# Root steps of the routing stage as two-tensor operations, and half of the low weight halves on VectorE

## The chip, the core and the metric

The kernel runs on one core of one Trainium2 chip. Five engines take part: TensorE (PE in the profile, its weight loads PEld), VectorE (DVE), ScalarE (ACT), GpSimd (POOL) and SyncE, which only issues transfers (SP). Each engine works through its own list of instructions in order and waits on semaphores for the others. The metric is the device time of one execution in microseconds (us); the time of a kernel is the median of its runs.

## What is computed

Four layers on `x` of 4 x 1024 rows of 256 numbers, with a context of 77 rows per batch:

```python
x = x + L0_xattn(layernorm(x), ctx)          # attention over the 77 context rows
x = x + L0_ffn(layernorm(x))                 # 8 experts of width 1024, 2 picked per row
x = x + L1_xattn(ctx, ctx, layernorm(x))     # attention with its own projections
x = x + L1_ffn(layernorm(x))                 # quantised rows and ternary weights

def _layernorm(x, eps=1e-05):
    m, v = mean(x), var(x)
    return (x - m) / sqrt(v + eps)
...
logits = xf @ w_router; probs = softmax(logits)
topk_w, topk_idx = top_k(probs, 2)
h = gelu(einsum('te,ieh->tih', xf, w1) + b1)
out = einsum('tih,ihe->tie', h, w2) + b2     # weighted by the picks and summed
```

## The kernel before, in words

There are two stages. The **routing stage** (0 to 207 us) does the first attention, the second layernorm, the router, and writes every row to the place in the buffer `sent` that its two experts read. Beside that it loads the expert weights and splits each into a high half in 16 bits and a low half (the rest). The **expert stage** (from 207 us on) runs 37 blocks of 256 rows through the experts on TensorE, with the last two layers woven between.

The routing stage takes its 4096 rows in eight parts of 512 and runs twelve periods. In period n every engine does one step of several parts at once, in an order written out by hand in a loop on each engine; the table `AT1` says which part a step takes in period n.

- VectorE, in period n: the statistics of part n-2 behind the first attention (`stats2`) and of part n of the input (`stats1`), the maxima of the scores (`max1`), then `rstds`: the reciprocal square roots of both variances by a guess in integers and three Newton steps, fourteen small instructions on 4 or 8 numbers per partition, nearly each waiting for the one ahead. Its end raises `roots`, called R below (R7 for period 7). Behind it: `places` (the slots of part n-4, raises `placed`), `low_rows` (a 128x1024 subtraction), `low_half` of weight piece 4n, `gate_max` (its end releases the exponentials of the router on ScalarE), the picks, and `x1`.
- GpSimd, in period n: `numbered`, then `send` of part n-4 (eight indirect transfers, from `placed` of VectorE on), then `low_half` of the pieces 4n+1, 4n+2 and 4n+3: `hi` and the loaded piece in, `lo` out, a 128x1024 subtraction each. Periods 0 to 3 have low halves alone, 4 to 7 have both, 8 to 11 have sends alone.
- ScalarE: `rows_cast` (waits for the sends of an earlier part to land), the high halves of four pieces, the exponentials, `norm1` (waits for `roots`), `gate_exps`, `norm2`.
- SyncE, in period n: store of a finished part, load of the next part of x (waits for `norm2`), then four pieces of weights into the four `stage` buffers, each once the low half of the piece that stood there is made (`low_done`).

Three buffers hold parts of x, so the load of part n+1 in period n waits for `norm2` of part n-2, which is done in the same period. Pieces 4n and 4n+1 are of w1 (`w1l`), 4n+2 and 4n+3 of w2 (`w2l`).

Of the kernel before, what the change touches and what calls it, by code (L numbers as in the profile page):

```python
# [19 lines left out]
ALU = mybir.AluOpType  # L20
# [5 lines left out]
I32 = mybir.dt.int32  # L26
# [3 lines left out]
P = 128  # L30
# [5 lines left out]
ST, TJ = 2, 4  # L36
# [29 lines left out]
LN_EPS = 1e-5  # L66
# [27 lines left out]
def build(nc, x, ctx_in, w0, b0, wr, w1, b1, w2, b2, wk, wv, bv, wq, bq, wo, bo, wg, wu, wd, out):  # L94
# [7 lines left out]
    with ExitStack() as keep:  # L102
        def sb(name, shape, dt, stack=keep):
            return stack.enter_context(nc.sbuf_tensor(name, shape, dt))

        def sem(name):
            return keep.enter_context(nc.semaphore(name))
# [12 lines left out]
        ones = sb("ones", [P, P], F32)  # L120
        iota8 = sb("iota8", [P, E], F32)
        magic = sb("magic", [P, 1], F32)
        unmagic = sb("unmagic", [P, 1], F32)
        ones16 = sb("ones16", [2, P], F16)
        wr_sb = sb("wr_sb", [P, KD, E], F32)
# [61 lines left out]
        mv = sb("mv", [P, 2, TJ, 2], F32, s1)  # L187
        nt = sb("nt", [P, 5, 2, TJ], F32, s1)
# [70 lines left out]
        consts_made, pool_order, vec_order = sem("consts_made"), sem("pool_order"), sem("vec_order")  # L259
# [39 lines left out]
        def part_at(n, stage_name):  # L299

            u = n - AT1[stage_name]
            return u if 0 <= u < PARTS else None
# [73 lines left out]
        def stage_piece(q):  # L376

            return q // 4, q % 4 // 2, q % 2

        def weight_at(q):  # L380

            e, which, half = stage_piece(q)
            if which == 0:
                return slice(e * KD + half, e * KD + half + 1)
            return slice(e * KH + half * (KH // 2), e * KH + (half + 1) * (KH // 2))

        def staged(q):
            k = 1 if stage_piece(q)[1] == 0 else KH // 2
            return stage[q % STAGES][:].rearrange("p (k c) -> p k c", k=k)
# [198 lines left out]
        def _(pool):  # L588
            g = nc.gpsimd
# [4 lines left out]
            g.memset(onesb[:], 1.0)  # L594
            g.memset(ones16[:], 1.0)
            g.memset(magic[:], MAGIC)
            g.memset(unmagic[:], -MAGIC)
            g.memset(snap[:, 0, :], 0.0)
            g.memset(xn1[:, :, D - 1:D], 1.0)
# [17 lines left out]
            def low_half(q):  # L617

                which = stage_piece(q)[1]
                hi, lo = ((w1h, w1l), (w2h, w2l))[which]  # L620
                pool.wait_ge(high_done[q % STAGES], q // STAGES + 1)
                g.tensor_tensor(lo[:, weight_at(q), :], staged(q), hi[:, weight_at(q), :], ALU.subtract)\  # L622
                 .then_inc(low_done[q % STAGES], 1)

            def numbered(u):

                s = u % 2
                if u >= 2:
                    pool.wait_ge(rows_sent[s], 16 * TJ * TOP * (u // 2))
                o.did(g.iota(tail_ids(rows[s][:]), [[P, TJ], [0, 1]], base=u * TJ * P, channel_multiplier=1))  # L630
                o.clear()

            def send(u):

                s = u % 2
                pool.wait_ge(placed, u + 1)
                pool.wait_ge(rows_low, u + 1)
                for n in range(TJ * TOP):
                    g.indirect_dma_start(sent, bass.IndirectOffsetOnAxis(x_slot[s][:, n:n + 1], 0),  # L639
                                         rows[s][:, n // TOP, :], None).then_inc(rows_sent[s], 16)  # L640

            o.clear()
            for n in range(PERIODS):
                more, u = part_at(n, "halves"), part_at(n, "send")
                if u is not None:
                    numbered(u)
                    send(u)
                if more is not None:
                    for q in range(1, 4):
                        low_half(4 * more + q)  # L650

            o = Order(pool, pool_order3)
# [396 lines left out]
        def _(dve):  # L1049
            v = nc.vector  # L1050
# [5 lines left out]
            def step(instruction):  # L1056
                o.did(instruction)
                o.sync()

            def part_stats(src, which_):  # L1060

                for j in range(TJ):
                    last = v.bn_stats(stat[:, j, :], src[:, j, :])  # L1063
                step(last)
                for j in range(TJ):
                    last = v.bn_aggr(mv[:, which_, j, :], stat[:, j, :])
                step(last)

            def stats1(u):
                dve.wait_ge(x_in[u % XA], 16 * (u // XA) + 16)  # L1070
                part_stats(xa[u % XA], 0)

            def stats2(u):
                dve.wait_ge(x1_made, u + 1)
                part_stats(xa[u % XA], 1)

            def rstds(n):

                one, two = part_at(n, "stats1"), part_at(n, "stats2")
                if one is None and two is None:  # L1080
                    return
                if one:
                    dve.wait_ge(ln1, one)
                if two:
                    dve.wait_ge(ln2, two)
                of = slice(0 if one is not None else 1, 2 if two is not None else 1)
                ve, y, minus_half, t, off = (nt[:, i, of, :] for i in range(5))
                step(v.tensor_scalar(ve, mv[:, of, :, 1], LN_EPS, None, ALU.add))  # L1088
                v.tensor_scalar(minus_half, ve, -0.5, None, ALU.mult)
                step(v.tensor_scalar(t.bitcast(I32), ve.bitcast(I32), 1, None, ALU.logical_shift_right))  # L1090
                step(v.tensor_scalar(y.bitcast(I32), t.bitcast(I32), -1.0, float(0x5F3759DF), ALU.mult, ALU.add))
                for _ in range(3):
                    step(v.tensor_tensor(t, y, y, ALU.mult))  # L1093
                    step(v.tensor_tensor(t, t, minus_half, ALU.mult))  # L1094
                    step(v.scalar_tensor_tensor(y, t, 1.5, y, ALU.add, ALU.mult))  # L1095
                v.scalar_tensor_tensor(off, mv[:, of, :, 0], -1.0, y, ALU.mult, ALU.mult).then_inc(roots, 1)

            def max1(u):
                dve.wait_ge(score_mm, u + 1)
                neg_max(nmax, by_tile(score1_ps, M), score_max)  # L1100
# [18 lines left out]
            def low_half(q):  # L1119

                which = stage_piece(q)[1]
                hi, lo = ((w1h, w1l), (w2h, w2l))[which]
                dve.wait_ge(high_done[q % STAGES], q // STAGES + 1)
                v.tensor_tensor(lo[:, weight_at(q), :], staged(q), hi[:, weight_at(q), :], ALU.subtract)\  # L1124
                 .then_inc(low_done[q % STAGES], 1)
# [36 lines left out]
            def places(u):  # L1162

                s = u % 2
                dve.wait_ge(rank_mm, u + 1)
                step(v.tensor_tensor(prod[:].rearrange("p (j k) e -> p j k e", k=TOP),
                                     hot[s][:].rearrange("p (j k) e -> p j k e", k=TOP),
                                     rank_ps.unsqueeze(2).to_broadcast([P, TJ, TOP, E]), ALU.mult))
                step(v.tensor_reduce(rk2[:], prod[:], AX.X, ALU.add))
                v.scalar_tensor_tensor(x_slot[s][:], ex2[s][:], float(REGION), rk2[:], ALU.mult, ALU.add)\  # L1170
                 .then_inc(placed, 1)
# [6 lines left out]
                v.tensor_copy(w[:, :, D - 1:D], bcols[:, column:column + KD].unsqueeze(2)).then_inc(ready, 1)  # L1178

            stats1(0)  # L1180
            rstds(0)
            dve.wait_ge(setup_mm, 3)
            dve.wait_ge(setup_out, 2)
# [15 lines left out]
            for n in range(PERIODS):  # L1199
                if part_at(n, "stats2") is not None:  # L1200
                    stats2(part_at(n, "stats2"))
                if n and part_at(n, "stats1") is not None:
                    stats1(part_at(n, "stats1"))
                if part_at(n, "max1") is not None:
                    max1(part_at(n, "max1"))
                if n:
                    rstds(n)
                if part_at(n, "places") is not None:
                    places(part_at(n, "places"))
                if part_at(n, "low_rows") is not None:  # L1210
                    low_rows(part_at(n, "low_rows"))
                if part_at(n, "halves") is not None:
                    low_half(4 * part_at(n, "halves"))
                if part_at(n, "gate_max") is not None:
                    gate_max(part_at(n, "gate_max"))
                if part_at(n, "picks") is not None:
                    picked_experts(part_at(n, "picks"))
                if part_at(n, "x1") is not None:
                    x1(part_at(n, "x1"))
                o.clear()  # L1220
# [162 lines left out]
            for n in range(NBLK):  # L1383
                t, more = tile_at(n - TILE0 - 1), n + 1 < NBLK
# [510 lines left out]
```

## Time and profile before

| | |
|---|---|
| three runs | 814.89, 816.22, 816.55 us; median 816.22 |
| the profiled execution | 813.51 us, its span 811.7 us |
| PE, PEld | 704.5 us (87%), 565.7 us (70%) |
| DVE, ACT, POOL | 567.1 us (70%), 513.4 us (63%), 360.0 us (44%) |
| mean granted TensorE clock | 0.882 |

The busy shares are means over both stages. In the expert stage TensorE is busy nearly all the time; in the routing stage no engine is, and what counts there is which wait ends last in each period. A row of the chain of waits gives the start, the length and the work that the end of the span hung on; a row of the timeline gives start, length, engine, line and operation of one instruction (or of several merged, with their count), and in brackets the idle time ahead of it and who ended that. An instruction that is held while it runs shows this as length, not as idle time.

### The profile page before, as it was taken

To read this page: it belongs to the slowest core of one execution; us is meant where nothing else is said; L and a number is where in the kernel's file an instruction comes from. 1 tells how busy PE (TensorE), PEld (TensorE's weight loads), DVE (VectorE), ACT (ScalarE), POOL (GpSimd) and SP (SyncE) were. 2 spreads that over 40 slices of the span, in tenths; PEclk is the share of its full clock that TensorE was granted. 3 is DMA by queue.
4 is the path that set the end of the run, shared out by engine and by line. 5 is a ranking of instruction groups with operands and counts; after the bars stand their busy time and mean duration, and the time that the engine had idled before them with its cause. 6 is when DMAs were issued, how large, how long until landed. Compare 5 with 4: busy or idle time off the path is not lost.

```text
span 811.7 us, 18208 instructions
## 1 busy us (share of the span) xinstructions
PE 704.5 (87%) x5190; PEld 565.7 (70%) x5240; DVE 567.1 (70%) x1663; ACT 513.4 (63%) x992; POOL 360.0 (44%) x644
## 2 busy tenths in 40 slices
PE   5688757852799999999999999999999999998665
PEld 3557646742688888888788887877887887885322
DVE  3769888774466644455778688688778778776884
ACT  4677666531344533545778777777877877875865
POOL 1543777767232223445453453543544544535310
PEclk9895565555899999999999999999999999999767
DMA  7646566322567956324343543543443444434223
GB/s 252 196 148 209 175 211 210 131 99 101 149 168 200 209 92 108 53 42 72 55 72 75 87 76 64 91 76 71 82 74 74 80 74 77 76 47 72 60 64 80
DMA packets 154575, 88.31 MB, mean 109 GB/s; under 512 B 104925, under 2 KB 149616, under 8 KB 154482
## 3 DMA queue, kind: packets, MB, share of 16 engines
q1 hardware_dynamic: 139889, 67.95, 33.7%
q0 software_dynamic: 14304, 18.92, 13.7%
q8 instruction: 50, 0.82, 0.4%
q14 instruction: 44, 0.35, 0.2%
q10 hardware_dynamic: 288, 0.27, 0.1%
HBM read 33.50 MB, written 31.32 MB: 80 GB/s over the span
## 4 chain that ended last, share of the span: by engine, by line
PE 66%; DVE 15%; ACT 5%; issue 5%; DMA 4%; POOL 4%; SPq 1%; ACTq 0%; DVEq 0%; POOLq 0%
PE ps L1484 64%; DMA xa<-in_x 3%; DVE nt L1088 2%; PE ps L1487 2%; DVE stat L1063 2%; POOL x_rows L667 1%; DVE hm L1346 1%; ACT xn L731 1%; POOL sent L639 1%; DVE rows L1117 1%; DVE nt L1094 1%; DVE w1l L1124 1%; DMA stage<-in_L_ffn_w 1%; DVE nt L1093 1%; DVE nt L1095 1%
## 5 line engine op out<-in xcount | busy, mean ns | idle before, releaser
L667 POOL DMA_INDIRECT x_rows<-by,meta x78 | 125.3, 1606 | 281.5 <-ACT by L860 255.7
L1484 PE MATMUL ps<-bxT,w1h 128*128 128x256 f16 x1248 | 208.2, 274 | 8.2 <-issue 8.2
L1484 PE MATMUL ps<-w2h,hidh 128*128 x624 | 171.3, 274 | 0.0
L1484 PE MATMUL ps<-w2h,hidl 128*128 x624 | 171.0, 274 | 0.0
L1484 PE MATMUL ps<-w2l,hidh 128*128 x624 | 171.0, 274 | 0.0
L1484 PE MATMUL ps<-bxT,w1l 128*128 128x256 f16 x624 | 170.9, 274 | 0.0
L849 ACT ACTIVATE hid<-ps,bcols 128x256 f32<-128x256 f32 x312 | 127.1, 468 | 49.8 <-PE ps L1484 47.5
L1260 DVE CAST hidh<-hid 128x512 f16<-128x512 f32 x156 | 69.3, 444 | 104.7 <-ACT hid L849 56.0
L1484 PEld LDWEIGHTS ps<-bxT,w1h 128*128 x1248 | 120.8, 98 | 30.0 <-issue 8.3
L1262 DVE TENSOR_TENSOR hidl<-hid,hidh 128x512 f16<-128x512 f32 x156 | 108.0, 692 | 5.4
L639 POOL DMA_INDIRECT sent<-rows,x_slot x64 | 66.7, 1042 | 40.9 <-DVE x_slot L1170 22.1
L1484 PEld LDWEIGHTS ps<-w2h,hidh 128*128 128x128 f16 x624 | 61.9, 99 | 12.7
L1484 PEld LDWEIGHTS ps<-w2l,hidh 128*128 128x128 f16 x624 | 61.2, 98 | 8.1
L1484 PEld LDWEIGHTS ps<-bxT,w1l 128*128 x624 | 61.3, 98 | 7.5
L1484 PEld LDWEIGHTS ps<-w2h,hidl 128*128 128x128 f16 x624 | 61.2, 98 | 7.4
L860 ACT ACTIVATE by<-ps,meta 128x256 f32<-128x256 f32 x78 | 32.3, 463 | 44.7 <-PE ps L1484 44.7
L1487 PE MATMUL ps<-ident,xn 128*128 128x128 f32 x192 | 36.9, 347 | 20.3 <-ACT xn L721 11.2
L897 ACT ACTIVATE xn<-xe_all,nt 128x255 f32<-128x255 f32 (+1 forms) x64 | 34.9, 592 | 30.6 <-POOL nt L679 29.7
L1484 PE MATMUL ps<-wuT,xqT 128*128 128x512 bf16 x126 | 39.9, 402 | 14.8 <-DVE w1h L1338 8.3
L674 POOL TENSOR_TENSOR nt<-nt 128x2 f32<-128x2 f32 x96 | 40.2, 419 | 22.0 <-DVE nt L1276 16.9
L1487 PEld LDWEIGHTS ps<-ident,xn 128*128 128x128 f32 x192 | 29.6, 181 | 28.1 <-ACT xn L721 13.6
L622 POOL TENSOR_TENSOR w2l<-stage,w2h 128x1024 f16<-128x1024 f32 x16 | 33.8, 2126 | 24.5 <-ACT w2h L712 24.5
(201 smaller groups left out, 1310.3 us busy)
## 6 DMA issues: line engine op xcount, KB each, us to landing
stage<-in_L_ffn_w SPq DMA_DIRECT2D x32, 512.0 KB, 5.3
xa<-in_x SPq DMA_DIRECT2D x8, 512.0 KB, 5.0
x_rows<-xa SPq DMA_DIRECT2D x8, 512.0 KB, 6.3
xe_all<-x_rows SPq DMA_DIRECT2D x16, 256.0 KB, 2.9
out<-xe_all SPq DMA_DIRECT2D x16, 256.0 KB, 2.4
sent<-zrow SPq DMA_DIRECT2D x9, 265.0 KB
xe_all<-in_L_ffn_w_gate SPq DMA_DIRECT2D x4, 512.0 KB, 5.4
xe_all<-in_L_ffn_w_up SPq DMA_DIRECT2D x4, 512.0 KB, 5.4
```

Of the source, the lines that this page charges most:

```text
L622: g.tensor_tensor(lo[:, weight_at(q), :], staged(q), hi[:, weight_at(q), :], ALU.subtract)\
L639: g.indirect_dma_start(sent, bass.IndirectOffsetOnAxis(x_slot[s][:, n:n + 1], 0), rows[s][:, n // TOP, :], None).then_inc(rows_sent[s], 16)
L667: g.indirect_dma_start(x1_rows, bass.IndirectOffsetOnAxis(tail_ids(meta[n % 2][:], U32)[:, h, :], 0), by[:, h, :], None, compute_op=ALU.ad ...
L674: step(g.tensor_tensor(t, y, y, ALU.mult))
L849: last = a.activation(hid[nth % 2][:, c, :], ps[:, nth % 3, c * BLK:(c + 1) * BLK], ACT.Gelu_apprx_tanh, bias=bcols[:, bass.ds(e * KH + (3 ...
L860: last = a.activation(by[:, h, :], by_ps[:, h, :], ACT.Copy, scale=tail_f32(meta[n % 2][:])[:, h, bass.ds(e, 1)])
L897: last = a.activation(dst[:, j, 0:width], src[:, j, 0:width], ACT.Identity, bias=numbers[:, 4, j:j + 1], scale=numbers[:, 1, j:j + 1])
L1063: last = v.bn_stats(stat[:, j, :], src[:, j, :])
L1260: o.did(v.tensor_copy(hidh[:, c, :], hid[nth % 2][:]))
L1262: v.tensor_tensor(hidl[:, c, :], hid[nth % 2][:], hidh[:, c, :], ALU.subtract).then_inc(hid_split, 1)
L1484: return nc.tensor.matmul(out_, lhsT, rhs, start=first, stop=last)
L1487: return nc.tensor.matmul(out_, in_, identity, start=True, stop=True, is_transpose=True)
```

## The change

`rstds` loses its four `tensor_scalar` instructions. Three `scalar_tensor_tensor` instructions stand there instead: each takes the same number in its scalar place and a second tensor that is one column spread over the shape, of ones, of zeros (`nothing`) or of the integer guess (`guess`). `minus_half` is gone; the factor -0.5 goes into the first instruction of each Newton step, which so becomes a `scalar_tensor_tensor` as well. So `rstds` has 13 instructions, all of them with two tensors from SBUF. GpSimd fills the two new columns at the start, and VectorE waits for the constants ahead of the first `rstds`.

`low_half` of piece 4n+1 moves from GpSimd to VectorE, behind that of piece 4n.

```diff
+        nothing = sb("nothing", [P, 1], I32)
+        guess = sb("guess", [P, 1], I32)
...
                 if more is not None:
-                    for q in range(1, 4):
+                    for q in range(2, 4):
                         low_half(4 * more + q)
...
-                ve, y, minus_half, t, off = (nt[:, i, of, :] for i in range(5))
-                step(v.tensor_scalar(ve, mv[:, of, :, 1], LN_EPS, None, ALU.add))
-                v.tensor_scalar(minus_half, ve, -0.5, None, ALU.mult)
-                step(v.tensor_scalar(t.bitcast(I32), ve.bitcast(I32), 1, None, ALU.logical_shift_right))
-                step(v.tensor_scalar(y.bitcast(I32), t.bitcast(I32), -1.0, float(0x5F3759DF), ALU.mult, ALU.add))
+                ve, y, t, off = (nt[:, i, of, :] for i in (0, 1, 3, 4))
+                shape = [P, of.stop - of.start, TJ]
+                step(v.scalar_tensor_tensor(ve, mv[:, of, :, 1], LN_EPS, ones[:, 0:1].unsqueeze(2).to_broadcast(shape),
+                                            ALU.add, ALU.mult))
+                step(v.scalar_tensor_tensor(t.bitcast(I32), ve.bitcast(I32), 1, nothing[:, 0:1].unsqueeze(2).to_broadcast(shape),
+                                            ALU.logical_shift_right, ALU.bitwise_or))
+                step(v.scalar_tensor_tensor(y.bitcast(I32), t.bitcast(I32), -1.0, guess[:, 0:1].unsqueeze(2).to_broadcast(shape),
+                                            ALU.mult, ALU.add))
                 for _ in range(3):
-                    step(v.tensor_tensor(t, y, y, ALU.mult))
-                    step(v.tensor_tensor(t, t, minus_half, ALU.mult))
+                    step(v.scalar_tensor_tensor(t, y, -0.5, y, ALU.mult, ALU.mult))
+                    step(v.tensor_tensor(t, t, ve, ALU.mult))
                     step(v.scalar_tensor_tensor(y, t, 1.5, y, ALU.add, ALU.mult))
...
             stats1(0)
+            dve.wait_ge(consts_made, 1)
             rstds(0)
...
                     low_half(4 * part_at(n, "halves"))
+                    low_half(4 * part_at(n, "halves") + 1)
```

GpSimd, in the periods that have sends and low halves (`sent<-rows,x_slot` is a send, `w1l` and `w2l` are low halves), before:

```order
L639 DMA sent<-rows,x_slot 35072x530 x8
L622 TENSOR_TENSOR w1l<-stage,w1h 128x1024
L622 TENSOR_TENSOR w2l<-stage,w2h 128x1024 x2
L630 IOTA rows 128x4
L90 ISA
L639 DMA sent<-rows,x_slot 35072x530 x8
L622 TENSOR_TENSOR w1l<-stage,w1h 128x1024
L622 TENSOR_TENSOR w2l<-stage,w2h 128x1024 x2
```

and the same place of the changed kernel:

```order
L643 DMA sent<-rows,x_slot 35072x530 x8
L626 TENSOR_TENSOR w2l<-stage,w2h 128x1024 x2
L634 IOTA rows 128x4
L90 ISA
L643 DMA sent<-rows,x_slot 35072x530 x8
L626 TENSOR_TENSOR w2l<-stage,w2h 128x1024 x2
```

Between two rounds of sends stand two low halves in place of three.

VectorE, from the end of `max1` into `rstds` of a middle period (`nt` holds the numbers of the roots, `mv` the means and variances), before:

```order
L1054 TENSOR_REDUCE nmax<-ps 128x4
L1088 TENSOR_SCALAR nt<-mv 128x8
L1089 TENSOR_SCALAR nt<-nt 128x8
L1090 TENSOR_SCALAR nt<-nt 128x8
L1091 TENSOR_SCALAR nt<-nt 128x8
L1093 TENSOR_TENSOR nt<-nt 128x8
L1094 TENSOR_TENSOR nt<-nt 128x8
L1095 SCALAR_TENSOR_TENSOR nt<-nt 128x8
```

and now, from the same place:

```order
L1058 TENSOR_REDUCE nmax<-ps 128x4
L1093 SCALAR_TENSOR_TENSOR nt<-mv,ones 128x8
L1095 SCALAR_TENSOR_TENSOR nt<-nt,nothing 128x8
L1097 SCALAR_TENSOR_TENSOR nt<-nt,guess 128x8
L1100 SCALAR_TENSOR_TENSOR nt<-nt 128x8
L1101 TENSOR_TENSOR nt<-nt 128x8
L1102 SCALAR_TENSOR_TENSOR nt<-nt 128x8
```

Four one-tensor instructions have become three two-tensor ones. VectorE further on in the same period, before:

```order
L1166 TENSOR_TENSOR prod<-hot,ps 128x64
L1169 TENSOR_REDUCE rk<-prod 128x8
L1170 SCALAR_TENSOR_TENSOR x_slot<-ex,rk 128x8
L1117 TENSOR_TENSOR rows<-xn,rows 128x4x256
L1124 TENSOR_TENSOR w1l<-stage,w1h 128x1024
L1129 TENSOR_REDUCE gmax<-ps 128x4
L1130 TENSOR_TENSOR glog<-ps,gmax 128x32
```

and now:

```order
L1173 TENSOR_TENSOR prod<-hot,ps 128x64
L1176 TENSOR_REDUCE rk<-prod 128x8
L1177 SCALAR_TENSOR_TENSOR x_slot<-ex,rk 128x8
L1124 TENSOR_TENSOR rows<-xn,rows 128x4x256
L1131 TENSOR_TENSOR w1l<-stage,w1h 128x1024 x2
L1136 TENSOR_REDUCE gmax<-ps 128x4
L1137 TENSOR_TENSOR glog<-ps,gmax 128x32
```

A second low half of the same shape stands ahead of `gate_max`.

## Rows read from the trace of the kernel before

**Rows 1.** The page's chain that ended last: its shares by line.

```profile
PE ps L1484 64%; DMA xa<-in_x 3%; DVE nt L1088 2%; PE ps L1487 2%; DVE stat L1063 2%; POOL x_rows L667 1%; DVE hm L1346 1%; ACT xn L731 1%; POOL sent L639 1%; DVE rows L1117 1%; DVE nt L1094 1%; DVE w1l L1124 1%; DMA stage<-in_L_ffn_w 1%; DVE nt L1093 1%; DVE nt L1095 1%
```

**Rows 2.** The chain in order of time: start, length, work.

```profile
96.17 3.83 DVE nt L1088
...
156.85 4.14 DVE nt L1088
```

**Rows 3.** Timeline of GpSimd, from the sends of period 7 to those of period 8.

```profile
143.97 1.73 POOL L639 DMA_INDIRECT sent<-rows,x_slot  x1 [3.30 <-DVE x_slot L1170]
146.01 0.97 POOL L639 DMA_INDIRECT sent<-rows,x_slot  x1 [0.30 <-issue]
...
153.67 0.97 POOL L639 DMA_INDIRECT sent<-rows,x_slot  x1 [0.30 <-issue]
154.66 2.13 POOL L622 TENSOR_TENSOR w1l<-stage,w1h 128x1024 f16<-128x1024 f32 x1
156.74 4.20 POOL L622 TENSOR_TENSOR w2l<-stage,w2h 128x1024 f16<-128x1024 f32 x2
...
164.29 1.73 POOL L639 DMA_INDIRECT sent<-rows,x_slot  x1 [3.26 <-DVE x_slot L1170]
```

**Rows 4.** Timeline of VectorE, end of the roots of period 6 and period 7.

```profile
122.59 0.17 DVE L1096 SCALAR_TENSOR_TENSOR nt<-mv,nt 128x8 f32<-128x8 f32 x1
...
136.70 3.92 DVE L1088 TENSOR_SCALAR nt<-mv 128x8 f32<-128x8 f32 x1
...
140.65 0.17 DVE L1089 TENSOR_SCALAR nt<-nt 128x8 f32<-128x8 f32 x1
140.73 0.16 DVE L1090 TENSOR_SCALAR nt<-nt 128x8 int32<-128x8 int32 x1
...
142.94 0.17 DVE L1096 SCALAR_TENSOR_TENSOR nt<-mv,nt 128x8 f32<-128x8 f32 x1
...
143.61 1.22 DVE L1117 TENSOR_TENSOR rows<-xn,rows 128x1024 f16<-128x1024 f32 x1
144.75 1.22 DVE L1124 TENSOR_TENSOR w1l<-stage,w1h 128x1024 f16<-128x1024 f32 x1
145.88 0.18 DVE L1129 TENSOR_REDUCE gmax<-ps 128x4 f32<-128x32 f32 x1
```

**Rows 5.** Timelines of GpSimd and VectorE in period 3.

```profile
62.39 2.12 POOL L622 TENSOR_TENSOR w1l<-stage,w1h 128x1024 f16<-128x1024 f32 x1 [3.60 <-ACT w1h L712]
```

```profile
62.47 2.07 DVE L1094 TENSOR_TENSOR nt<-nt 128x8 f32<-128x8 f32 x1
```

**Rows 6.** Timelines in period 9: low rows on VectorE, second send on GpSimd.

```profile
177.83 1.23 DVE L1117 TENSOR_TENSOR rows<-xn,rows 128x1024 f16<-128x1024 f32 x1 [0.99 <-ACT rows L768]
```

```profile
178.42 1.48 POOL L639 DMA_INDIRECT sent<-rows,x_slot  x1 [0.30 <-issue]
```

**Rows 7.** Timeline of all engines: the way from the router to the next load of x.

```profile
129.67 0.37 SPq L417 DMA_DIRECT2D xa<-in_x  x1
...
134.46 1.41 DVE L1063 BATCH_NORM_STATS2 stat<-xa 128x6 f32<-128x256 f32 x4 [0.38 <-DMA xa<-in_x]
...
146.32 0.23 ACT L772 ACTIVATE pe_<-glog 128x32 f32<-128x32 f32 x1 [1.11 <-DVE glog L1130]
```

**Rows 8.** Periods 0 to 2: VectorE's first low half, then the chain of waits.

```profile
19.79 1.23 DVE L1124 TENSOR_TENSOR w1l<-stage,w1h 128x1024 f16<-128x1024 f32 x1 [3.98 <-ACT w1h L712]
```

```profile
20.79 2.24 POOL w1l L622
23.04 4.47 DMA stage<-in_L_ffn_w
...
28.49 1.32 ACT pr L752 x8
...
44.80 6.40 PE ps L1484 x24
```

**Rows 9.** Busy time by stretch; the clock is the third number from the end.

```profile
33.16:57.06 23.90, 20.66 (x108) 14.46 (x108) 14.23 (x45) 17.60 (x34) 8.87 (x5) 1.00 0.39 119
```

More of the change, by code:

```diff
@@ L596, in _ @@
             g.memset(magic[:], MAGIC)
+            g.memset(nothing[:], 0)
+            g.memset(guess[:], 0x5F3759DF)
             g.memset(unmagic[:], -MAGIC)
```

## The prediction

> **What bounds the kernel now.** I first read the chain that ended last. Nearly two thirds of it is TensorE's matmul line [rows 1], and nearly all of that is the expert stage, which the diff doesn't touch. So the question is when that stage may begin, and the change lies wholly ahead of it. Of the routing stage the chain shows one instruction that has no business there: the first root step, a tensor_scalar on 8 numbers per partition, 3.83 us long in period 5 and 4.14 us in period 8 [rows 2], with periods 6 and 7 between them alike, four in all. The step behind it, of the same kind and size, takes 0.17 us [rows 4]. So I laid the timelines of VectorE and GpSimd side by side. The long step of period 7 ends at 136.70 + 3.92 = 140.62, and the next runs at 140.65 [rows 4]; in period 8 the chain's piece ends at 156.85 + 4.14 = 160.99, where GpSimd's two w2l subtractions end, 156.74 + 4.20 = 160.94 [rows 2, 3]. The small step is held while GpSimd makes low halves, and through both of them.
>
> That closes a loop: roots end on VectorE, places, eight sends on GpSimd, three low halves, which hold the next roots. From send to send it is 164.29 - 143.97 = 20.32 us: sends 10.67 (to 153.67 + 0.97), gap 0.02, low halves 6.28 (154.66 to 160.94), and 3.35 for the rest of the roots, the places and the start of the send [rows 3]. The loop is turned four times, from period 4 to period 8. The other way round a period has room: A, the point at which VectorE comes to the first root step, lies at 136.70, 13.94 us behind the end of the roots before (122.59 + 0.17, R6), and the step then waits almost 4 us [rows 4].
>
> **The change, part by part.** *One low half less on GpSimd.* It takes 6.28 - 4.20 = 2.08 us out of the loop [rows 3]. After it the sends are followed by the w2l pair alone.
>
> *The first root steps.* Are the new ones still held? No row shows a scalar_tensor_tensor with two SBUF tensors meeting a low half. The bounds are nothing, and the whole rest of the pair. The nearest row is a tensor_tensor with two SBUF tensors in period 3: begun at 62.47, 0.08 us behind a low half, it took 2.07 us and ended with it [rows 5]. I take held, as that row is. Then the gain is not that the step escapes the low halves, it is that the low halves end sooner. The Trainium skill (SBUF — State Buffer, section "Who interferes with whom") speaks against this half of the change too: a VectorE instruction with two SBUF inputs contends with a GpSimd instruction that reads SBUF, and the one that comes second waits to the end. By that rule the sum is the one below; if a row of the changed kernel went against it, it is rival C.
>
> *One step fewer.* The removed minus_half costs the distance of L1089 to L1090, 0.08 us [rows 4]; the other steps cost what they cost before, since kinds and sizes are near the same. The two memsets and the added wait for constants lie at the start, long before the first roots, beside the first load: nothing.
>
> *One low half more on VectorE.* Low rows, low half and the maximum behind them start at 143.61, 144.75 and 145.88 [rows 4], so a second low half costs 1.14 us. Behind it stand gate_max and all that follows on VectorE; ScalarE waits for glog (1.11 us idle ahead of the exponentials) and then goes on to norm2, the load of x and the next part's statistics, which waited 0.38 us for that load [rows 7]. So A moves to R + 13.94 + 1.14 = R + 15.08. It has cover: the end of the w2l pair lies at R + 0.86 (143.97 - 143.11) + 10.67 + 0.02 + 4.20 = R + 15.75, if the sends take what they take now. Only 0.67 us of cover is left, and all of the 1.14 would show were that gone.
>
> *The second low half beside the sends.* The first send of a period takes 1.73 us against 0.97 of the others; it starts 0.36 us behind the low rows' start and ends at 145.70, which is 0.87 us behind their end at 144.83 [rows 3, 4]. That this is no matter of being first shows in period 9, where the second send is the long one: 1.48 us, begun at 178.42 beside low rows that end at 179.06, ended 0.84 us later [rows 6]. So a send that begins beside a big two-tensor subtraction waits for its end. Today the second send starts at 146.01, just as the low half ends (145.97). The second low half would run from 145.88 to 147.10, so the second send is held to 147.10 and ends 0.87 us behind, at 147.97 in place of 146.98: 1.0 us more in the loop. The bounds are 0 (not held) and 2.2 us (both low halves held through, 2 x 1.14); I take 1.0. With it the cover of the line before is 1.67 us.
>
> The skill's same section says that a tensor_tensor takes only the read side of the shared pair and infers that making a DMA's descriptors needs the write side, so that it would not stall a send. The rows of periods 7 and 9 go against that; by the rule alone the 1.0 us would not be there, which is rival B.
>
> *The way into the loop.* In period 0 the load of piece 5 waits for the low half of piece 1: now GpSimd's, which ends at 20.79 + 2.24 = 23.03, then a landing of 4.47 us, the exponentials at 28.49, and on to TensorE's long piece at 44.80 [rows 8]. On VectorE it would end at 19.79 + 1.23 + 1.14 = 22.16: 0.87 us earlier, and what follows moves along. In period 3 the hold of 2.07 us goes, since the low half that made it is GpSimd's w1l [rows 5]: 2.07 - 0.17 = 1.9. Against that stand 1.14 us of a second low half in period 3 ahead of gate_max; and 0.08 is saved. Sum: -0.87 - 1.9 - 0.08 + 1.14 = -1.7 us. Holds in periods 1 and 2 change too, but there TensorE is late anyway (6.40 us in one piece). I give this sum -0.9 to -3.0.
>
> **The sum.** A turn becomes 20.32 - 2.08 - 0.08 + 1.0 = 19.16 us; four turns give 4 x -1.16 = -4.6, and the way in -1.7: -6.3 us. Behind period 8 no engine has low halves to make, so the gain is carried to the start of the expert stage and to the end. The profiled execution took 813.51 us for a span of 811.7; the median of the runs is 2.7 us above it. I take the difference off the median: 816.22 - 6.3 = **809.9 us**, with its own range 807.4 (way in -3.0, send 0.7) to 811.5 (-0.9 and 1.2).
>
> **The rivals.** *B, the second send is not held.* The loop saves 1.0 more in each of four turns: -10.3 us, 805.9. A at R + 15.08 is still ahead of the pair's end at R + 15.75. Against it: rows 3 and 6.
>
> *C, the new scalar_tensor_tensor steps slip past the low halves.* Then four steps run free, and the first tensor_tensor, the fifth, is the one held; 0.8 us less stands behind the release in each turn: -6.3 - 3.2 = -9.5 us, 806.7. Against it: the held tensor_tensor of rows 5, which has as many SBUF inputs.
>
> *D, the sends are held through both low halves.* The turn is 20.32 - 2.16 + 2.2 = 20.36, so nothing is gained in the loop and only the way in is left: 814.7, within the noise. For it: GpSimd has to find a gap between two subtractions that stand back to back; against it: today's first send finds one, at 144.83, ahead of the low half.
>
> *E, the load of x becomes the late one.* Piece 4n+5 no longer waits for GpSimd, so its 512 KB follow the load of x at once. If they share its time, the statistics come late by up to a piece's landing, 4.47 us [rows 8]. It decides from 1.67 us of lateness on; at 4.47 a turn grows by 4.47 - 1.67 = 2.8, so four turns give 4 x (2.8 - 1.16) = +6.6, with the way in +4.9: 821.1, slower. Against it: the load of x is issued ahead of the pieces (129.67) and piece 4n+4 follows it directly already.
>
> *F, TensorE's clock.* From 33.16 to 57.06 the granted clock was 1.00, the upper level (2.4 GHz), with 20.66 us of matmul work in 23.90 [rows 9]. If work that begins some 0.9 us sooner finds the lower level (1.2 GHz) there, the 6.40 us of the chain's piece [rows 8] double, and with the shorter ones about it some 9 us are lost: 819.
>
> **How the numbers follow.** Forecast 0.48, B 0.14, C 0.13, D 0.11, E 0.07, F 0.07. The likeliest is 809.9. From 805.2 to 814.8 lie the forecast, B, C and D; outside lie F, most of E, and B and C where the way in gives more. A measurement of this kernel can tell about 0.2% (1.6 us) from no change. Faster by more: the forecast, B, C, half of D and some of E, 0.82. Within: the other half of D and some of E, 0.08. Slower: F and what is left of E, 0.10.
>
> **What would show it.** GpSimd has two low halves of 4.2 us together between sends, and send to send is near 19.2 us. VectorE's first root step in periods 5 to 8 is still long, near 1.7 us (C: 0.17 us there, a long tensor_tensor behind). The second send in periods 4 to 7 is near 2 us (B: 0.97; D: the first one near 4). The roots of period 8 end near 157 in place of 163.4. The statistics of x idle for the load by more than 1.7 us: E. The clock between 33 and 57 us below 1: F. The prediction is wrong if the time goes elsewhere than into this loop.

## The result and the profile after

The changed kernel took 808.33 us (median of four runs, 808.14 to 808.73), the kernel before 815.56 us (median of four, the profiled execution among them). The ratio is 0.9919, with a 95% interval of 0.9904 to 0.9934: about 0.8% faster. The profiled execution took 808.26 us for a span of 806.5; against the one of before that is 5.2 us less, in span as in time, while the medians stand 7.2 us apart. The profiled execution of before was the fastest of its runs.

The page of the changed kernel, its busy times by engine (us, share of the span, instructions) and the shares of the chain that ended last, beside [rows 1]:

```profile
PE 701.5 (87%) x5240; PEld 562.0 (70%) x5240; DVE 560.2 (69%) x1661; ACT 512.8 (64%) x992; POOL 347.4 (43%) x638
...
PE ps L1493 65%; POOL sent L643 3%; PE ps L1496 2%; DMA sent<-rows,x_slot 2%; DVE stat L1067 2%; POOL x_rows L671 1%; DMA xa<-in_x 1%; DVE hm L1355 1%; ACT xn L725 1%; DVE xa L1116 1%; ACT w1h L716 1%; ACT pr L756 1%; DMA stage<-in_L_ffn_w 1%; DVE w1l L1131 1%; DVE nt L1093 1%
```

VectorE made eight more big subtractions, one in each of periods 0 to 7, and yet was busy for 6.9 us less (567.1 before): much of its time before had been small steps that were held. The first root step fell from 2% of the chain (L1088) to 1% (L1093). The sends rose from 1% to 3%, and new in the chain is their landing at 2%.

GpSimd's timeline over two turns, to be read against [rows 3]:

```profile
120.64 1.73 POOL L643 DMA_INDIRECT sent<-rows,x_slot  x1 [3.22 <-DVE x_slot L1177]
122.67 1.94 POOL L643 DMA_INDIRECT sent<-rows,x_slot  x1 [0.30 <-issue]
...
132.29 4.21 POOL L626 TENSOR_TENSOR w2l<-stage,w2h 128x1024 f16<-128x1024 f32 x2
...
139.80 1.73 POOL L643 DMA_INDIRECT sent<-rows,x_slot  x1 [3.21 <-DVE x_slot L1177]
141.84 1.94 POOL L643 DMA_INDIRECT sent<-rows,x_slot  x1 [0.30 <-issue]
...
158.92 1.73 POOL L643 DMA_INDIRECT sent<-rows,x_slot  x1 [3.16 <-DVE x_slot L1177]
```

From first send to first send it is 139.80 - 120.64 = 19.16 and 158.92 - 139.80 = 19.12 us; the two turns ahead took 19.14 and 19.11. The second send has grown from 0.97 to 1.94 us, and the sends are followed by two low half subtractions instead of three.

VectorE's timeline in the first of these turns, and the same step in the next, to be read against [rows 4]:

```profile
116.29 1.08 DVE L1093 SCALAR_TENSOR_TENSOR nt<-mv,ones 128x8 f32<-128x8 f32 x1
117.40 0.17 DVE L1095 SCALAR_TENSOR_TENSOR nt<-nt,nothing 128x8 int32<-128x8 int32 x1
...
120.28 1.22 DVE L1124 TENSOR_TENSOR rows<-xn,rows 128x1024 f16<-128x1024 f32 x1
121.41 2.35 DVE L1131 TENSOR_TENSOR w1l<-stage,w1h 128x1024 f16<-128x1024 f32 x2
...
135.27 1.27 DVE L1093 SCALAR_TENSOR_TENSOR nt<-mv,ones 128x8 f32<-128x8 f32 x1
```

The first root step is still held: 1.08 and 1.27 us here, 1.97 in period 5 and 2.72 in period 8, where it took 3.83 to 4.14 before [rows 2, 4]. The second send, begun at 122.67, ends at 124.61, which is 0.85 us behind the end of the two low halves (121.41 + 2.35 = 123.76).

The chain of waits on either side of these turns (start, length, work):

```profile
93.03 5.78 DMA sent<-rows,x_slot
...
131.30 5.83 DMA sent<-rows,x_slot
...
138.18 1.99 ACT w1h L716 x2
```

The chain now runs through the landing of a period's last send, 5.8 us from that send's start. ScalarE's cast waits for it (5.37 us idle ahead of 98.90, 5.01 ahead of 137.21), and behind the cast stand two high halves, the exponentials, `norm1`, TensorE, `x1` and the statistics, up to the first root step. That way begins at the sends of one period and ends in the roots two periods later. The chain is followed back from what let the first root step begin; that the step is then held by GpSimd shows only as its length, so nearly all of its 1.08 to 2.72 us is room that is still left on this way.

The experiments below were timed in two series, each beside runs of the kernel before on the same chip (median 814.0 us of 13 runs, 813.9 of 7). The first four tell the parts of the change apart, the others follow the new way through the landing.

### The profile page after: what moved, and what is told of

The parts are those of the page before. It is cut to its first block, busy times and chain, and to the rows that moved or that the text cites. A ratio compares the mean times of both kernels' runs of the same rounds, so it can differ in the third digit from the quotient of the medians.

```text
span 806.5 us, 18251 instructions
## 1 busy us (share of the span) xinstructions
PE 701.5 (87%) x5240; PEld 562.0 (70%) x5240; DVE 560.2 (69%) x1661; ACT 512.8 (64%) x992; POOL 347.4 (43%) x638
## 4 chain that ended last, share of the span: by engine, by line
PE 67%; DVE 13%; POOL 5%; issue 5%; ACT 5%; DMA 4%; SPq 1%; ACTq 0%; DVEq 0%; POOLq 0%
PE ps L1493 65%; POOL sent L643 3%; PE ps L1496 2%; DMA sent<-rows,x_slot 2%; DVE stat L1067 2%; POOL x_rows L671 1%; DMA xa<-in_x 1%; DVE hm L1355 1%; ACT xn L725 1%; DVE xa L1116 1%; ACT w1h L716 1%; ACT pr L756 1%; DMA stage<-in_L_ffn_w 1%; DVE w1l L1131 1%; DVE nt L1093 1%
## 5 line engine op out<-in xcount | busy, mean ns | idle before, releaser
L643 POOL DMA_INDIRECT sent<-rows,x_slot x64 | 70.4, 1100 | 40.2 <-DVE x_slot L1177 21.4
```

## Experiment 1: only the new root steps

The changed kernel with its low halves put back:

```diff
-                    for q in range(2, 4):
+                    for q in range(1, 4):
                         low_half(4 * more + q)
...
                     low_half(4 * part_at(n, "halves"))
-                    low_half(4 * part_at(n, "halves") + 1)
```

> The new root steps alone; the low halves lie as in the kernel before (one on VectorE, three on GpSimd). My theory: a step with two SBUF tensors is held by a low half just as the tensor_scalar was, so the first step of the roots in periods 5 to 8 is still near 3.9 us long, a turn of the loop from send to send stays at 20.2 to 20.3 us, and the time moves by the removed step alone, under 0.1 us a period: ratio 0.998 to 1.000. Rival: four steps slip past and the first tensor_tensor is held in their place, which leaves 0.8 us less behind the release in four turns, 3.2 us: ratio 0.996, with turns of 19.5 us.

Measured: 813.29 us, ratio 0.9992 (0.9982 to 1.0001). VectorE's timeline, the one held step of period 3 and the first two root steps of period 6, then GpSimd's beside the latter:

```profile
61.82 1.98 DVE L1102 SCALAR_TENSOR_TENSOR nt<-nt 128x8 f32<-128x8 f32 x1
...
114.97 4.12 DVE L1093 SCALAR_TENSOR_TENSOR nt<-mv,ones 128x8 f32<-128x8 f32 x1
119.13 0.17 DVE L1095 SCALAR_TENSOR_TENSOR nt<-nt,nothing 128x8 int32<-128x8 int32 x1
```

```profile
114.85 4.21 POOL L626 TENSOR_TENSOR w2l<-stage,w2h 128x1024 f16<-128x1024 f32 x2
```

The new form is held as the old one was: from 114.97 to 119.09, and GpSimd's pair ends at 119.06. In period 3 it is a later step, of the same kind, that a low half holds (1.98 us). Rival C, which let these steps slip past, falls. The turns took 20.41, 20.19, 20.28 and 20.22 us, about 0.1 less than before (81.46 us for the four), which is the step saved. The root half of the change gives nothing that the runs can tell from no change.

## Experiment 2: only the moved low half

The kernel before, root steps untouched, with the other half of the change:

```diff
-                    for q in range(1, 4):
+                    for q in range(2, 4):
                         low_half(4 * more + q)
...
                     low_half(4 * part_at(n, "halves"))
+                    low_half(4 * part_at(n, "halves") + 1)
```

> The low half of piece 4n+1 on VectorE, with the root steps of the kernel before. My theory: this is the whole gain. Two low halves between the sends, a turn of 19.2 us, the first step, a tensor_scalar, held to the end of the pair: ratio 0.991 to 0.993, within 0.5 us of the changed kernel. Rival: both halves of the change are needed (a tensor_scalar waits where the new steps find a gap between two low halves): ratio 0.994 to 0.996, turns near 20.

Measured: 807.62 us, ratio 0.9925 (0.9908 to 0.9942), against 0.9919 (0.9904 to 0.9934) for the whole change. VectorE's and GpSimd's timelines:

```profile
113.87 1.55 DVE L1088 TENSOR_SCALAR nt<-mv 128x8 f32<-128x8 f32 x1
```

```profile
118.78 1.73 POOL L639 DMA_INDIRECT sent<-rows,x_slot  x1 [3.32 <-DVE x_slot L1170]
120.81 1.94 POOL L639 DMA_INDIRECT sent<-rows,x_slot  x1 [0.31 <-issue]
...
138.03 1.73 POOL L639 DMA_INDIRECT sent<-rows,x_slot  x1 [3.31 <-DVE x_slot L1170]
```

The old tensor_scalar is held for the shorter rest of GpSimd's pair (1.55 us), the second send takes the same 1.94 us, and the turn is 19.25. So the gain is that of the moved low half, and a hold becomes shorter because GpSimd's work beside it ends earlier, not because the held instruction has another form.

## Experiment 3: one more subtraction beside the sends

To price the disputed 1.0 us of the second send by itself: the kernel before, with a subtraction of 128x640 into a buffer that nobody reads, on VectorE ahead of its low half. GpSimd keeps all it had.

```diff
+        unused = sb("unused", [P, 1, 640], F16, s1)
...
+            def extra(q):
+                dve.wait_ge(high_done[q % STAGES], q // STAGES + 1)
+                o.did(v.tensor_tensor(unused[:], staged(q)[:, :, 0:640], w1h[:, weight_at(q), 0:640], ALU.subtract))
...
+                    extra(4 * part_at(n, "halves"))
                     low_half(4 * part_at(n, "halves"))
```

> The kernel before with one more two-tensor subtraction on VectorE, 128x640 into a tile that nobody reads, ahead of its low half; nothing else is changed and no work is left out. It costs VectorE some 0.74 us a period and moves the low half under the second send. My theory (a send that begins beside a big two-tensor subtraction waits for its end): the second send of periods 4 to 7 grows from 0.97 to near 1.6 us, a turn from 20.3 to 20.9 us, and with 0.74 us ahead of the loop in period 3 the time grows by 3.2 us: ratio 1.004. Rival (sends are not held, the long first send has another cause): the second send stays at 0.97 us, the 0.74 us in periods 4 to 7 hide under the hold of 3.9 us, and only 0.7 us are added: ratio 1.001.

Measured: 818.08 us, ratio 1.0046 (1.0029 to 1.0063). GpSimd's and VectorE's timelines at the same place:

```profile
126.73 1.73 POOL L640 DMA_INDIRECT sent<-rows,x_slot  x1 [3.31 <-DVE x_slot L1175]
128.76 1.54 POOL L640 DMA_INDIRECT sent<-rows,x_slot  x1 [0.30 <-issue]
...
147.64 1.73 POOL L640 DMA_INDIRECT sent<-rows,x_slot  x1 [3.30 <-DVE x_slot L1175]
```

```profile
127.50 0.82 DVE L1130 TENSOR_TENSOR unused<-stage,w1h 128x640 f16<-128x640 f32 x1
128.24 1.22 DVE L1125 TENSOR_TENSOR w1l<-stage,w1h 128x1024 f16<-128x1024 f32 x1
```

The second send, 0.97 us before [rows 3], is 1.54 here and 1.94 with a whole low half more. It ends at 130.30, 0.84 us behind the last subtraction (128.24 + 1.22 = 129.46). The turn grew by just this: it took 147.64 - 126.73 = 20.91 us, the same turn of the kernel before 143.97 - 123.62 = 20.35, and 20.35 + 0.57 = 20.92. Rival B falls: a subtraction on VectorE lengthens the loop through the send, although no instruction waits on a semaphore for it. The four turns took 2.1 us more (168.53 - 84.98 = 83.55 against 81.46), half of the 4.1 us lost; the rest lies ahead of them, since the first send comes at 84.98 (82.83 before). That is more than the 0.74 us expected there, and TensorE's clock rose late in this execution too (last section).

The Trainium skill (SBUF — State Buffer, section "Who interferes with whom") gives the hold of experiment 1 as its rule for two SBUF inputs, and there the trace agrees (4.12 us). Its inference that a tensor_tensor leaves the making of a DMA's descriptors alone doesn't hold for these sends: they are indirect transfers issued by GpSimd, and 1.54 and 1.94 us stand against 0.97. Such a send also takes its row numbers from `x_slot` in SBUF, and no run tells which part of it waits.

## Experiment 4: three of the four low halves on VectorE

Is GpSimd's loop still the only limit? The changed kernel with piece 4n+2 moved too, behind the picks, where it should meet fewer sends:

```diff
-                    for q in range(2, 4):
+                    for q in range(3, 4):
                         low_half(4 * more + q)
...
                     picked_experts(part_at(n, "picks"))
+                if part_at(n, "halves") is not None:
+                    low_half(4 * part_at(n, "halves") + 2)
```

> The changed kernel with a third low half, that of piece 4n+2, on VectorE between the picks and x1, where VectorE waits some 1.1 us for TensorE; GpSimd keeps one. My theory (GpSimd's sends and low halves with the roots are the loop that binds): the loop loses 2.1 us and gets up to 1.0 back by one more held send; the way over the load of x then binds at 17.6 to 18.6 us a turn. Turns of 18.1 to 18.6 us in place of 19.1, 2 to 4 us less than the changed kernel: ratio 0.986 to 0.990. Rival (VectorE has no room left): 1.1 us more in each of eight periods on the way to the next part, ratio 0.996 to 1.002.

Measured: 806.41 us, ratio 0.9904 (0.9887 to 0.9920). GpSimd's timeline, the first send of periods 5, 6 and 7; then VectorE's, and the chain of waits ahead of it:

```profile
99.06 1.00 POOL L643 DMA_INDIRECT sent<-rows,x_slot  x1 [3.21 <-DVE x_slot L1177]
...
119.19 1.73 POOL L643 DMA_INDIRECT sent<-rows,x_slot  x1 [5.91 <-DVE x_slot L1177]
...
137.32 1.00 POOL L643 DMA_INDIRECT sent<-rows,x_slot  x1 [3.23 <-DVE x_slot L1177]
```

```profile
115.76 0.16 DVE L1093 SCALAR_TENSOR_TENSOR nt<-mv,ones 128x8 f32<-128x8 f32 x1
```

```profile
92.64 5.65 DMA sent<-rows,x_slot
```

The expectation of 18.1 to 18.6 us for every turn missed: turns of 18.07 and 18.13 us alternate with 20.13 and 19.57. In the long ones the first root step is free (0.16 us) and comes late: the chain ahead of it goes back to the last send of two periods before, 92.64 + 5.65 = 98.29, the cast, and on. From the first send of period 4 (80.99) to that of period 6 (119.19) it is 38.20 us, two turns of 19.10, as much as the changed kernel's own two (120.64 - 82.39 = 38.25). So a second loop stands close behind the first one and closes over two turns: sends, landing, cast, high halves, exponentials, `norm1`, TensorE, `x1`, statistics, roots, sends. In the changed kernel both are nearly level, and taking more off GpSimd alone bought little: the interval of the ratio overlaps that of the changed kernel.

## Experiment 5: the weight loads in another order

The landing takes 5.8 us, while behind the last send of period 7 the cast follows after 3.6 (150.46 to 154.03). Is it the loads of w1 that run beside it? In the changed kernel the pieces are loaded in the order 4n, 4n+2, 4n+1, 4n+3.

```diff
-                    for q in range(4):
+                    for q in (0, 2, 1, 3):
                         load_piece(4 * part_at(n, "weights") + q)
```

> The changed kernel with the four pieces of weights asked for in the order 0, 2, 1, 3, so that piece 1 of a period, which the change let go at once, waits again for a low half of GpSimd. Asked here: whether the 512 KB that now follow the load of x at once are what made the last send of a period land 5.8 us after its start (in the kernel before 4.1 to 4.8 in the same periods). If so: 4 to 4.8 us again, the first root step of periods 6 and 7 held 1.6 us or more in place of 1.1 to 1.3. Rival (the landing is long for another reason): 5.5 to 6 us still. The time by either: within 2 us of the changed kernel, since GpSimd's loop sets the period.

A single run: 813.18 us, span 811.4. The time missed its expectation, for a reason that has nothing to do with the landing: in the first periods piece 4n+1 now waits behind piece 4n+2, and the first send came at 86.52 in place of 82.39. The turns behind it were as before that move, 19.10 to 19.16. ScalarE's timeline, the casts that wait for the landing in periods 5 to 7:

```profile
100.99 1.06 ACT L772 ACTIVATE rows<-xn 128x1024 f16<-128x1024 f32 x1 [3.34 <-DMA sent<-rows,x_slot]
121.51 1.06 ACT L772 ACTIVATE rows<-xn 128x1024 f16<-128x1024 f32 x1 [3.57 <-DMA sent<-rows,x_slot]
139.93 1.06 ACT L772 ACTIVATE rows<-xn 128x1024 f16<-128x1024 f32 x1 [4.34 <-DMA sent<-rows,x_slot]
```

The last sends of the periods ahead began at 97.14, 116.26 and 135.41, so the casts follow them by 3.9, 5.3 and 4.5 us, against 5.9, 5.8 and 5.9 in the changed kernel (98.90, 117.87 and 137.21 behind 93.03, 112.12 and 131.30). Shorter in all three, but by 2.0, 0.5 and 1.4 us, and the neighbours moved as well. The longer hold that was expected of it, 1.6 us or more in periods 6 and 7, did not come (0.48 and 1.07 us): ahead of the first root step of period 6 the chain now stands on a load of weights that a low half of GpSimd lets go and that takes 4.78 us (100.71 to 105.49). What makes the landing of the sends long stays open.

## Experiment 6: the second low half at another place

The changed kernel with VectorE's second low half behind the picks, where the forecast's 1.0 us of the second send should go away:

```diff
                     low_half(4 * part_at(n, "halves"))
-                    low_half(4 * part_at(n, "halves") + 1)
...
                     picked_experts(part_at(n, "picks"))
+                if part_at(n, "halves") is not None:
+                    low_half(4 * part_at(n, "halves") + 1)
```

> The changed kernel with the second low half of VectorE moved behind the picks, ahead of x1, where VectorE waits about 1 us for TensorE. My theory: a send that begins beside it is held wherever it stands, so the second send is 0.97 us again and one of the fourth to sixth is near 1.9; a turn stays at 18.6 to 19.2 us. Period 3 no longer pays 1.14 us ahead of the router's maximum. Together 1 to 3 us less than the changed kernel: ratio 0.988 to 0.991. Rival (only subtractions that stand back to back hold a send): no send is held, turns of 18.2 us, 4 to 5 us less: ratio 0.986.

Measured: 806.48 us, ratio 0.9910 (0.9894 to 0.9927). VectorE's and GpSimd's timelines in period 5:

```profile
105.66 1.22 DVE L1131 TENSOR_TENSOR w1l<-stage,w1h 128x1024 f16<-128x1024 f32 x1
```

```profile
105.84 1.88 POOL L643 DMA_INDIRECT sent<-rows,x_slot  x1 [0.31 <-issue]
```

The second send is short again, and the fifth, begun 0.18 us behind the subtraction's start, is the long one: it ends at 107.72, 0.84 us behind the subtraction. So in two periods the cost only changed its place (turns 19.01 and 19.05). In the two others a send had begun 0.20 and 0.11 us ahead of the subtraction and was not held (0.97 us), the next began within 0.14 us of its end, and the turn was 18.21 and 18.15 us. The price hangs on where a send begins, and the place in the program sets that only roughly. In time, this is not to be told from the changed kernel.

## Experiments 7 and 8: the high halves ahead of the cast

On the second loop the cast on ScalarE waits for the landing with two high halves queued behind it, whose weights have long been there. Both kernels turn these round: experiment 7 on the kernel of experiment 4, experiment 8 on the changed kernel.

```diff
-                if part_at(n, "cast") is not None:
-                    rows_cast(part_at(n, "cast"))
                 if more is not None:
                     high_half(4 * more)
                     high_half(4 * more + 1)
+                if part_at(n, "cast") is not None:
+                    rows_cast(part_at(n, "cast"))
```

> The kernel with three low halves on VectorE, and ScalarE makes the high halves of pieces 4n and 4n+1 ahead of the cast of the rows, in the time in which it waits for the sends to land, not behind it. My theory: with three halves on VectorE what binds every second turn (20.1 and 19.6 us, the others 18.1) is last send, its landing, the cast, 2 us of high halves, the exponentials, the norm, TensorE, x1; taking the 2 us out of that way brings all turns to 18.1 to 18.6 us: ratio 0.984 to 0.988. Rival (the load of x or TensorE is as late): turns as before, ratio 0.990.

> The changed kernel with the same order on ScalarE (the two high halves ahead of the cast). My theory: in the changed kernel GpSimd's loop still binds, with 1.1 to 2.7 us of hold left on the first root step, so the way over the cast gains room and the time does not: the hold grows by 1 us or more, turns stay at 19.1 to 19.2 us, ratio 0.991 to 0.993. Rival (the way over the cast already binds): turns under 18.8 us, ratio 0.989 or less.

Experiment 7 measured 804.24 us, ratio 0.9875 (0.9859 to 0.9891): the lowest median here. Its interval lies below that of the changed kernel and just touches that of experiment 4. Experiment 8 measured 807.63 us, ratio 0.9918 (0.9901 to 0.9934), no different from the changed kernel. VectorE's first root step in period 6 of experiment 7, ScalarE's cast there, then the same step in experiment 8:

```profile
114.99 0.15 DVE L1093 SCALAR_TENSOR_TENSOR nt<-mv,ones 128x8 f32<-128x8 f32 x1
```

```profile
118.30 1.04 ACT L772 ACTIVATE rows<-xn 128x1024 f16<-128x1024 f32 x1
```

```profile
115.31 1.40 DVE L1093 SCALAR_TENSOR_TENSOR nt<-mv,ones 128x8 f32<-128x8 f32 x1
```

In experiment 7 ScalarE does the two high halves while the sends land: in periods 5 to 7 it sits idle ahead of the cast for 1.02 us at most, where it was 3.58 to 6.91 in experiment 4.

In experiment 8 the root step comes earlier (115.31 in place of 116.29, 0.6 of it from an earlier way in), is held longer for it in three of four periods (1.96, 1.40, 1.96 and 3.06 us, by 0.3 to 0.7 where 1 us or more was expected), and the turns stay at 19.08 to 19.17: in the changed kernel GpSimd's loop binds, and the way through the landing has a little room. In experiment 7, with one low half less on GpSimd, the same edit shortens the long turns: 17.86, 18.55, 18.75 and 17.72 us, and the root steps are free (0.15 and 0.16). There a third way comes up, the load of x, 4.99 us in the chain ahead of that root step.

## Why the prediction was right, and where not

*The sign and the place were right.* The gain lies in the loop between GpSimd's sends and VectorE's roots, and nothing but GpSimd's shorter share made it (experiment 2).

*The turn was right:* 19.16 us forecast, 19.11 to 19.16 measured. Its terms held one by one: two low halves of 4.20 to 4.23 us; the second send 1.78 in period 4 and 1.93 to 1.94 behind it, for a forecast of 1.97; the new steps held (experiment 1); one step less, 0.1 us. The roots of period 8 end at 158.06, not near 157, because the way in gave less.

*The way in was mis-sized:* -1.7 us forecast, 82.39 - 82.83 = -0.44 in the profiled execution, outside the term's range of -0.9 to -3.0. Its parts came. The load of piece 5 began 2.39 us behind VectorE's first low half (21.94 - 19.55) in place of 3.25 (23.04 - 19.79), 0.86 less for 0.87 forecast, and TensorE began 0.98 us sooner; in period 3 the hold of 2.07 us is gone. What ate it is TensorE's clock, a small form of rival F, and mostly ahead of the stretch in which I had looked for it. TensorE's timeline, first matmuls of the chain and the product behind them, of before, of the changed kernel and of experiment 2:

```profile
29.86 1.13 PE L1487 MATMUL ps<-ident,pr 128*77 128x128 f32 x4 [7.72 <-ACT pr L752]
30.79 3.42 PE L1484 MATMUL ps<-w1l 128*128 128x308 f32 x8
```

```profile
28.88 1.14 PE L1496 MATMUL ps<-ident,pr 128*77 128x128 f32 x4 [6.98 <-ACT pr L756]
29.81 4.32 PE L1493 MATMUL ps<-w1l 128*128 128x308 f32 x8
```

```profile
28.44 1.14 PE L1488 MATMUL ps<-ident,pr 128*77 128x128 f32 x4 [6.89 <-ACT pr L752]
29.37 3.16 PE L1485 MATMUL ps<-w1l 128*128 128x308 f32 x8
```

TensorE's busy time and clock in the changed kernel, two stretches (the clock is the third number from the end):

```profile
24.60:34.80 10.20, 5.92 (x17) 0.50 0.84 273
34.80:58.64 23.84, 20.60 (x112) 1.00 0.34 98
```

The granted clock stood at its lower level, 1.2 GHz, from 24.6 to 34.8 us, and at the upper one, 2.4 GHz, from there on; before it rose at 33.2 [rows 9], in experiment 2 at 31.2. The chain of waits through the product and the transposes behind it, before and then in the changed kernel:

```profile
31.00 3.21 PE ps L1484 x8
34.21 0.87 PE ps L1487 x8
```

```profile
30.02 4.11 PE ps L1493 x8
34.12 1.28 PE ps L1496 x8
```

That is 5.39 against 4.08 us, 1.31 more. Taken off, the way in is -0.44 - 1.31 = -1.75 us, the size forecast; that is a calculation, not a run. The runs scatter to the same extent: the first send came at 80.37 in experiment 2, where the clock rose early, and at 81.76 in experiment 1, where no low half had moved. Some of this lies ahead of anything that the change touches, since VectorE's first low half itself began at 19.79 before, at 19.55 in the changed kernel and at 19.21 in experiment 2.

*The cover was mis-sized, for a reason of its own.* The first root step was to come at R + 15.08 and to be held for 1.67 us; it came at 116.29 - 100.67 = R + 15.62 and 135.27 - 119.77 = R + 15.50, and was held for 1.08 and 1.27. In periods 5 and 8 it came at R + 14.80 and R + 14.04 and was held for 1.97 and 2.72. The forecast carried over the way from the roots before and added a low half. The way that ends last there now begins at the sends of two periods before, so each turn that becomes shorter takes some of its room away. The trace of before shows its beginning, a cast on ScalarE that sits idle 4.0 to 5.0 us for the landing in periods 5 to 7, and the prediction didn't follow it. It cost nothing here, since some 1 us of cover was left, but it is why experiment 4 gained so little.

*The sum.* Four turns gave 4 x 1.2 and the way in 0.44: 164.29 - 158.92 = 5.4 us by the first send of period 8, and 5.2 at the end, for a forecast of 6.3. The medians, 7.2 us apart, lie on the other side of it; why before's timed runs stood 1.4 to 3.0 us above its profiled one is not shown. In the later series, where the kernel before had medians of 814.0 and 813.9 us, experiments 2 and 8, with turns like those of the changed kernel, were 6.4 and 6.3 us faster. By the interval of the ratio the gain is 5.4 to 7.8 us, and 809.9 was forecast where 808.33 came. Taken off the profiled execution, 813.51, the same 6.3 us would have given 807.2 for the 808.26 measured: the choice of the base moved the forecast by more than the way in was off. D falls by the turn; E by the loads: the load of x was not what the first root step waited for, until experiments 7 and 8 had shortened the way through the landing (in experiment 8 the statistics of period 6 wait 0.58 us for it, and the step is held all the same).

## What to carry to other kernels

A tiny VectorE instruction that shows as microseconds long is held by what GpSimd does at that time; giving it another form changed nothing here, giving GpSimd less to do between its sends shortened each turn by just that much, less what the moved work cost the sends beside it. Before counting such a gain, look for the loops that close over two turns rather than one: their room shrinks with every turn that is shortened, and when it is gone, the next engine to relieve is another (in experiment 7 ScalarE, by doing work whose inputs are there ahead of work that waits).

## What the runs showed of the hardware that I had not expected

TensorE's clock rises at a different moment from one profiled execution to the next, with nearly the same work ahead: at 33.2 us before, 34.8 after, 31.2 to 32.5 in experiments 1, 2, 4 and 6, 34.1 to 35.9 in experiments 3, 7 and 8 (in experiment 5 TensorE began some 2 us later than in the others). The product that stands there took 3.15 to 3.42 us where the rise came by 33.2, and 4.23 to 4.32 us where it came later. Each kernel has one profile, so it is not shown whether the kernel or the single execution decides the moment.

A held VectorE instruction can wait through two GpSimd subtractions that stand back to back, or get in between them. In experiment 1 it waited for both (4.12 us). In period 1 of the changed kernel two root steps were held, one by each; VectorE's timeline, then GpSimd's:

```profile
24.07 0.54 DVE L1093 SCALAR_TENSOR_TENSOR nt<-mv,ones 128x4 f32<-128x4 f32 x1
24.64 2.05 DVE L1095 SCALAR_TENSOR_TENSOR nt<-nt,nothing 128x4 int32<-128x4 int32 x1
```

```profile
22.46 4.21 POOL L626 TENSOR_TENSOR w2l<-stage,w2h 128x1024 f16<-128x1024 f32 x2 [18.16 <-ACT w2h L716]
```

The first step ends at 24.61, about the middle of the pair, and the next at 26.69, as the pair ends at 26.67. Which of the two happens was not settled. Nor does a hold need two tensors in: in period 3 of the changed kernel a cast of 128x8 numbers (line 1153) took 1.88 us and ended at 71.76, as a low half of GpSimd ended at 71.74; in period 4, with no low half beside it, it took 0.17.
